# One block instead of four: a hybrid S4D, attention and mixture-of-experts layer whose stages wait only for each other's semaphores

## The edit

All four stages are emitted into one block. Each stage is now a set of functions, one for each engine, called in order on that engine. The drains, the clearing and the barrier between stages are gone; a single clearing stands at the end. Semaphores of ended stages are used again from the value they had reached. Where a stage needs what an earlier one wrote, it waits for that stage's semaphore: the queue engine waits for `slots_written` after it has loaded its tile numbers, TensorE for the shared expert's last addition and the tile list, VectorE for the tile list. GpSimd no longer waits at the end of a stage for its own scatters to land. The shared stage continues the attention stage's routing program, and its scatter of the third group comes right behind the attention stage's work on GpSimd and the statistics of the last two token tiles. Its buffers lie behind those of attention, so that they share no words.

The diff without changes of indentation, and without the many lines in which `sem` became `sem.sem` and a count gained `sem.base`:

```diff
-def front_stage(nc, t):
-    with ExitStack() as ctx:
-        sem = stage_semaphores(nc, ctx, "c_")
+def front_stage(nc, t, signals):
+    sem = signals.named("c_")
...
+    def slots_written(sp):
         sp.wait_ge(emptied, 16)
         sp.wait_ge(filled, 16 * NE)
+        route.sent_all(sp, NGRP)
+    def shared_added(eng):
+        eng.wait_ge(merged, NG + 2)
+    def tiles_listed(eng):
+        eng.wait_ge(listed, 1)
...
             route.dispatch(pool, g)
-        route.sent_all(pool, NGRP)
...
 def shared_stage
-        HF = t.arena[:, 0:2 * MT * BANK]
+    large = t.arena[:, attention.free:attention.free + 4 * MT * BANK]
+    HF = large[:, 0:2 * MT * BANK]
-        route = route_program(nc, t, sem, at[:, 6 * NE + SLOTS * (NE + 2):])
-        route.first, route.sent_first = first, SENT_IN_ATTENTION
+    route, batches = attention.route, attention.batches
...
     def gpsimd(pool):
         pool.wait_ge(var, 1)
         nc.gpsimd.tensor_tensor(m.rstd, m.vareps, t.MHALF, ALU.pow).then_inc(rstd, 1)
-        route.clear(pool)
         for g in range(SENT_IN_ATTENTION, NGRP):
-            if g >= first:
-                pool.wait_ge(rows_set, g - first + 1)
             route.dispatch(pool, g)
-        route.sent_all(pool, NGRP)
     def tensor(pe):
+        attention.added_all(pe)
+        for c in range(NB - TPB * 2, NB - 1):
+            batches.landed(pe, c)
         for g in range(NG):
...
 def routed_program
-    def sync(sp):
+    def sync(sp, ready):
             sp.load(regs, t.TILE[0:1, k, :])
+            if first:
+                ready(sp)
             for i in range(tiles_of(last)):
                 sp.dma_start_transpose(XST[i], tiles[mine[i]])
...
 def attention_stage
     def sync(sp):
         sp.dma_start(t.dram["spread"] ...)            # three constant tables
-        routed.sync(sp)
+        front.tiles_listed(sp)
+        routed.sync(sp, front.slots_written)
     def gpsimd(pool):
+        front.shared_added(pool)
         nc.gpsimd.memset(...)                         # eight buffers, then the masks
     def tensor(pe):
+        front.shared_added(pe)
+        front.tiles_listed(pe)
         routed.tensor(pe)
...
 def build
-        front_stage(nc, t)
-        attention_stage(nc, t)
-        shared_stage(nc, t, "g", ROUTED_IN_ATTENTION)
-        last_stage(nc, t, store=...)
+        front = front_stage(nc, t, signals)
+        attention = attention_stage(nc, t, signals, front)
+        shared = shared_stage(nc, t, signals, "g", attention)
+        last = last_stage(nc, t, signals, shared, ...)
+        block = ctx.enter_context(nc.Block())
+        @block.sync
+        def _(sp):
+            front.sync(sp)
+            attention.sync(sp)
+            shared.sync(sp)
+            last.sync(sp)
...
```

More of the change, by code:

```diff
@@ L93, in rows_of, with __init__, clear, new @@
     return m
[L96 to L108, removed]
+class Signal:
+    def __init__(self, handle, base):
+        self.sem, self.base = handle, base
+class Signals:
+    def __init__(self, nc, ctx):
+        self.nc, self.taken, self.spent = nc, [], []
+        def clear():
+            nc.clear_and_free_semaphores(self.taken)
+            nc.all_engine_barrier()
+        ctx.callback(clear)
+    def new(self, name):
+        handle = self.nc.alloc_semaphore(name=name)
+        self.taken.append(handle)
+        return Signal(handle, 0)
+    def named(self, prefix):
+        return lambda name: self.new(prefix + name)
+    def again(self, prefix):
+        def take(name):
+            return self.spent.pop(0) if self.spent else self.new(prefix + name)
+        return take
+    def retire(self, *ended):
+        for signal, count in ended:
+            self.spent.append(Signal(signal.sem, signal.base + count))
 def weight_jobs(t):
@@ L854, in front_stage, with norm_offsets @@
-    t.ROWS = t.late_rows
+                    ins = tt_(res, res, rn, ALU.add)
+                link(ins)
+            tiles = tiles_of(g)
+            for i in range(tiles.start, tiles.stop):
+                ins = dve.bn_stats(t.RSTATS[:, i, :], t.RES[:, i, :])
+            link(ins)
+            norm_statistics(dve, link, t.RSTATS[:, tiles, :], rows_of(t.NRM, tiles.start, tiles.stop)).then_inc(var.sem, 1)
+        m = rows_of(t.NRM, 0, NT)
+        def norm_offsets(g):
+            s = tiles_of(g)
+            dve.wait_ge(rstd.sem, rstd.base + g + 1)
+            stt(m.nmr[:, s], m.mean[:, s], -1.0, m.rstd[:, s], ALU.mult, ALU.mult).then_inc(nmr.sem, 1)
@@ new lines, in row_lows, with choose, order, split_step @@
+        def row_lows(g):
+            s = tiles_of(g)
+            dve.wait_ge(row_high.sem, row_high.base + g + 1)
+            tt_(ROWS[:, s, D:2 * D], XN[:, s, :], ROWS[:, s, 0:D], ALU.subtract).then_inc(rows_set.sem, 1)
+        def choose(g):
+            route.logits(dve, g, ps[7])
+            route.select(dve, g)
+        def order(g):
+            route.positions(dve, g, ps[7][:, P:2 * P])
+            route.place(dve, g)
+        def split_step(g):
+            dve.wait_ge(down_mm.sem, down_mm.base + g + 1)
+            dve.wait_ge(high.sem, high.base + g + 1)
+            tt_(H16[:, g % 2, 1], HF[:, g % 2], H16[:, g % 2, 0], ALU.subtract).then_inc(split.sem, 1)
@@ new lines, in merge_step @@
+        def merge_step(g):
+            dve.wait_ge(down_mm.sem, down_mm.base + g + 3)
+            res = t.RES[:, GT * g:GT * g + GT, :]
+            stt(res, ps[4 + g % 2].rearrange("p (j d) -> p j d", d=D), 1.0 / WS, res, ALU.mult, ALU.add).then_inc(merged.sem, 1)
+        products(0, 0)
+        products(0, 1)
+        x_statistics(3)
+        split_low(range(12, 16))
+        x_offsets(3)
+        products(1, 0)
+        products(1, 1)
+        statistics(0)
+        split_low(range(16, 18))
@@ new lines, in vector @@
+        offsets(0)
+        products(2, 0)
+        split_low(range(18, len(jobs)))
+        products(2, 1)
+        scale(0)
+        statistics(1)
+        residual_statistics(0)
+        offsets(1)
+        products(3, 0)
+        norm_offsets(0)
+        products(3, 1)
+        scale(1)
+        row_lows(0)
+        statistics(2)
+        residual_statistics(1)
+        offsets(2)
+        choose(0)
+        norm_offsets(1)
+        scale(2)
+        order(0)
+        statistics(3)
+        row_lows(1)
@@ new lines, in vector @@
+        residual_statistics(2)
+        offsets(3)
+        split_step(0)
+        norm_offsets(2)
+        scale(3)
+        residual_statistics(3)
+        row_lows(2)
+        choose(1)
+        order(1)
+        norm_offsets(3)
+        for g in range(1, NG):
+            group = g // 2 + 1
+            if g % 2 == 1 and g > 1 and group < NGRP:
+                choose(group)
+            split_step(g)
+            if g == 1:
+                row_lows(3)
+            merge_step(g - 1)
+            if g % 2 == 1 and g > 1 and group < NGRP:
+                order(group)
+                if group == NGRP - 1:
+                    tile_list(t, dve, link, E8, LISTS, ends_set, listed)
@@ L857, in tile_list @@
+    part.ended_late = [
+        *((job_in[i], 16 * len(range(i, len(jobs), NS))) for i in range(NS)), (job_high, len(jobs)), (job_low, len(jobs)),
+        (up_mm, MT * NG), (hidden, MT * NG + MT), (split, NG + 2), (high, NG), (primed, 1), (down_mm, NG + 2),
+        (merged, NG + 2), (rows_set, NGRP), *((turned[g], 16 * GRP) for g in groups[1:]), (emptied, 16),
+        (ends_set, 1), (filled, 16 * NE), (listed, 1)]
+    return part
 def tile_list(t, dve, link, E8, LISTS, ends_set, listed):
@@ L865, in tile_list @@
     link(tt(COUNT, last, t.BASE[0:1, 0, :], ALU.subtract))
-    dve.tensor_copy(t.ENDS, last).then_inc(ends_set, 1)
+    dve.tensor_copy(t.ENDS, last).then_inc(ends_set.sem, 1)
     link(ts(TILES, COUNT, TS - 1.0, 1.0 / TS, ALU.add, ALU.mult))
@@ L906, in route_program @@
     PK = small[:, 3 * GRP:5 * GRP].rearrange("p (k t) -> p k t", k=2)
-    ROWI = t.ROWS.bitcast(I32)
+    ROWI = rows.bitcast(I32)
     xs = t.dram["slots"]
@@ L963, in largest @@
     def largest(dve, g):
-        dve.wait_ge(logits_read, g - part.first + 1)
+        dve.wait_ge(logits_read.sem, logits_read.base + g - part.first + 1)
         first_of_largest(dve, O12[:, 0], M1)
@@ L980, in positions @@
     def positions(dve, g, bank):
-        dve.wait_ge(rank_mm, g - part.first + 1)
+        dve.wait_ge(rank_mm.sem, rank_mm.base + g - part.first + 1)
         base = t.BASE[:, g, :]
@@ L1318, in routed_program @@
     turned, target_in = [sem(f"turned{i}") for i in range(UN)], [sem(f"target_in{i}") for i in range(UN)]
-    y_out = [sem(f"y_out{i}") for i in range(4)]
+    y_out = [t.signals.new(f"{tag}_y_out{i}") for i in range(4)]
     up_mm, hidden, high, split, down_mm, y_set = (sem(n) for n in (
@@ new lines, in last_stage, with sync, gpsimd, tensor @@
+def last_stage(nc, t, signals, shared, store):
+    sem = signals.again("sg_")
+    routed = routed_program(nc, t, "g", sem, None)
```

(358 more changed lines are left out.)

2448 lines of the change are left out of this document (1058 added, 1390 removed).

## The program it belongs to

```python
x = L0_attn_a_x                                   # (16, 256, 128) fp32, 4096 tokens
x = x + s4d(layernorm(x))                         # long convolution by FFT, then layernorm
x = x + ffn(layernorm(x))
x = x + attention(layernorm(x))                   # 16 heads of 8, causal, ALiBi
x = x + ffn(layernorm(x))

def ffn(x):                                       # 8 experts, top 2, hidden 512, and one shared expert
    logits = x @ gate_w + gate_b
    top_w, top_i = top_k(logits, 2)
    combine = sum(softmax(top_w)[:, :, None] * one_hot(top_i, 8), axis=1)
    for e in range(8):
        out += combine[:, e:e+1] * (gelu(x @ w1[e] + b1[e]) @ w2[e] + b2[e])
    return out + gelu(x @ ws1 + bs1) @ ws2 + bs2
```

## The kernel as it stood

| what | us |
|---|---|
| median of 3 runs | 901.05 (900.11 to 901.35) |
| span of the profiled execution | 899.3 |
| busy: PE, DVE, ACT, POOL | 633.2, 635.0, 445.1, 456.7 |
| front stage: VectorE's last instruction starts; PE's first matmul of the routed experts | 208.44; 256.15 |
| attention: VectorE's last instruction starts; PE's first matmul of the shared expert | 673.44; 688.44 |
| shared expert: VectorE's last addition starts | 744.63 |
| last stage: PE's first matmul of the routed experts | 755.04 |

### Its profile

The page is one execution under the profiler, slowest core; times in us unless marked ns, Lnnn a source line. Parts: engine busy times, 40 slices in busy tenths (PEclk is TensorE's granted clock), DMA queues, the critical chain, the costliest instruction groups (busy, mean ns, idle before and its releaser), DMA issues. The chain is left out here.

```text
span 899.3 us, 21979 instructions
## 1 busy us (share of the span) xinstructions
PE 633.2 (70%) x7826; PEld 468.5 (52%) x7826; DVE 635.0 (71%) x1395; ACT 445.1 (49%) x873; POOL 456.7 (51%) x569
## 2 busy tenths in 40 slices
PE   0197973882059999324799998998963795999950
PEld 0073432562049999312566665665641564998850
DVE  6989988681048888387677777877741972888855
ACT  5632167670035555271766665665642242555534
POOL 1126767887637777510002222554573881677760
PEclk9978997896579999755899999999985997999985
DMA  9510001432134563242121322332111412454418
GB/s 287 132 37 1 0 0 45 83 80 58 44 60 90 102 93 84 85 162 60 45 83 50 91 73 73 78 105 74 49 36 37 80 34 48 84 97 93 93 27 281
DMA packets 131850, 70.51 MB, mean 78 GB/s; under 512 B 89535, under 2 KB 118725, under 8 KB 131746
## 3 DMA queue, kind: packets, MB, share of 16 engines
q1 hardware_dynamic: 121042, 50.46, 23.8%
q0 software_dynamic: 9088, 16.88, 6.9%
q10 hardware_dynamic: 1616, 1.77, 0.7%
HBM read 26.61 MB, written 30.50 MB: 64 GB/s over the span
## 5 line engine op out<-in xcount | busy, mean ns | idle before, releaser
L1437 ACT ACTIVATE ARENA<-banks,ARENA 128x256 f32<-128x256 f32 x312 | 122.2, 474 | 104.2 <-PE banks L1400 86.7
L2150 DVE TENSOR_REDUCE ARENA<-banks 128x4 f32<-128x1024 f32 (+1 forms) x128 | 122.7, 959 | 46.7 <-PE banks L1891 45.4
L1398 PE MATMUL banks<-ARENA,W1H 128*128 128x256 f16 x312 | 87.1, 279 | 65.3 <-DMA ARENA<-slots 58.2
L2072 ACT ACTIVATE ARENA<-banks 128x1536 f32<-128x1536 f32 x64 | 92.8, 1450 | 58.2 <-PE banks L1919 58.2
L1412 PE MATMUL banks<-W2L,ARENA 128*128 x624 | 110.8, 220 | 3.2 <-DVE ARENA L1450 2.4
L1414 PE MATMUL banks<-W2H,ARENA 128*128 x624 | 110.2, 219 | 0.0
L1413 PE MATMUL banks<-W2H,ARENA 128*128 x624 | 110.1, 219 | 0.0
L1388 POOL DMA_INDIRECT expert_out_g<-ARENA x78 | 80.6, 1034 | 47.7 <-issue 25.8
L1388 POOL DMA_INDIRECT expert_out_f<-ARENA x78 | 80.0, 1026 | 37.5 <-issue 25.8
L1471 DVE TENSOR_TENSOR ARENA<-ARENA 128x1024 f16<-128x1024 f32 x78 | 95.6, 1226 | 2.7
L1000 POOL DMA_INDIRECT slots<-ARENA,PLACE x64 | 77.6, 1212 | 28.4 <-issue 20.4
(11 more groups left out here) (312 smaller groups left out, 1812.0 us busy)
## 6 DMA issues: line engine op xcount, KB each, us to landing
spread<-ARENA SPq DMA_DIRECT2D x96, 64.0 KB, 2.1
ARENA<-expert_out_f SPq DMA_DIRECT2D x8, 512.0 KB, 7.4
ARENA<-spread SPq DMA_DIRECT2D x16, 256.0 KB, 3.0
ARENA<-spread SPq DMA_DIRECT2D x32, 128.0 KB, 3.0
ARENA<-expert_out_g SPq DMA_DIRECT2D x8, 512.0 KB, 7.3
XT<-in_w SPq DMA_DIRECT2D x10, 256.0 KB, 7.7
slots<-EMPTY SPq DMA_DIRECT2D x16, 129.0 KB, 4.5
ARENA<-in_w SPq DMA_DIRECT2D x8, 256.0 KB, 6.8
```

The lines of the kernel that those rows point to most:

```text
L1398: pe.matmul(out, t.W1H[:, e, ms], XST[i][:, 0], start=True, stop=False)
L1437: ins = nc.scalar.activation(HF[i % 2][:, m], UP[i % 2][:, m], ACT.Gelu, bias=BIAS[i % 4][:, m:m + 1], scale=1.0 / WS)
L2072: nc.scalar.activation(PR[x % 2], t.psum_all[:, 5:8, :], ACT.Exp, scale=1.0 / LOGIT).then_inc(exps, 1)
L2150: dve.tensor_reduce(MX[:, G // 2, tile, :, :, G % 2].rearrange("p s a -> p a s"), src, AX.X, ALU.max).then_inc(m_red, 1)
```

## Timing with the edit

The edit saved 2.7% of the run time.

The changed kernel took 878.04 us (median of 4 runs, 874.9 to 878.74) where the kernel before took 901.2 (median of 4 runs, 900.11 to 903.09): a ratio of 0.9732, with a 95% interval of 0.9715 to 0.9749. The profiled span went from 899.3 to 877.0 us; the profiled execution of the changed kernel was the slowest of its four.

A forecast was written before the change was run, and what follows sets the result against it. Bound, where the change acts, by GpSimd's scatters and the block ends behind them, not the compute engines. 8.8 + 15.3 = 24.1, plus about 1 for TensorE's clock: 901.05 - 25 = 876 us, range 869 to 882.

The forecast's parts named there:

- The first place: Front to attention: first transposing read no longer waits for tile numbers, constant tables and cleared buffers; 8.8 us off the path.
- The second place: Attention to shared: GpSimd's 11.97 us idle before the root of the last two tiles goes; root and scatters about 11.5 earlier.
- The third place: Shared to last: scatters end near 734.8, experts' first read near 737 rather than 752.30; 15.3 us earlier, second place included.
- the danger that the forecast named: All 32 scatters fall together with VectorE's copies, taking 97 us instead of 58.2, ending near 915; chance of slower 0.03.
- The shared expert just in time: Shared expert's matmuls start near 681 instead of 688.44, its last addition near 737 instead of 744.63, not holding up the experts.
- about 1 for matmuls that start the last stage with TensorE's clock less fallen: Start of last stage: TensorE's clock has fallen less when its matmuls begin, adding about 1 us of gain.

## Review

### Why the prediction was right, and which term failed

The forecast was 876 us, and the kernel took 878.04. The main cause is the end of the blocks. At three places (front stage to attention, attention to shared expert, shared expert to last stage) a chain that sets when the next stage starts, GpSimd's scatter of token rows (its "sends") and the transposing reads behind it, had to pass a drain, a clearing and a barrier. With the three block ends put back into the changed kernel, the semaphores left uncleared, it took 901.23 us, beside 902.03 for the kernel before: the whole gain was gone.

- **The first place, forecast at 8.8 us.** The attention stage's first read came 11.02 us behind the last send's end before and 1.51 after, so 9.5. The forecast allowed 2.09 for the send to land, the time of an expert's row write, and counted it from the send's end; the send lands 2.29 after its start, which is 1.33 after its end. With this one block end put back the kernel took 887.84 us, 9.8 more than the changed kernel, so the whole wait is in the time.
- **The second place, forecast at 11.5 us.** GpSimd's reciprocal square root for the last two token tiles (the root), which stands ahead of the sends, came 11.4 us closer behind VectorE's last statistics, and the sends went with it.
- **The third place, forecast to bring the second and third together to 15.3.** The last stage's first read came 25.0 us earlier and attention's 10.0, so they gained 15.0. Of the sends' earlier start, 0.6 us was lost again between the root and the last send. A send takes 0.96 us where nothing slows it and up to 2.87 beside VectorE's casts and subtractions; 15 of the 32 took over 1.2 us in either kernel, and their sum grew only from 47.3 to 48.2 us. So the danger that the forecast named, all 32 slowed in this way, did not come. The Trainium skill, "GPSIMD Engine Reference", section 1 (Specifications), says that GpSimd shares its SBUF interfaces with VectorE and contends with VectorE instructions that take two inputs from SBUF, among others. The trace agrees: the send at 678.81 took 2.73 us beside a subtraction of two SBUF tensors that ran from 678.42 to 680.71.
- **The shared expert just in time.** The forecast put its last addition level with the last stage's first read. It ended at 727.36, and the read went out at 727.33. The sends led, as the read still had to land: with the third group's sends held 9.5 us, and the shared expert left where it was, the kernel took 884.4 us, 6.4 more, and the read came 6.3 us behind the last addition. But the margin is small. With the first block end alone put back, the shared expert took 58.5 us from its first matmul to the end of its last addition instead of 55.9, ended 5.0 us behind the read, and led.
- **The step that failed: "about 1 for matmuls that start the last stage with TensorE's clock less fallen".** TensorE idled 5.2 us ahead of the last stage instead of 10.5, but its granted clock was 0.50, the lower level of 1.2 GHz, once it began, and its first matmuls took 0.39 to 0.42 us each as before. From the start of its first matmul there to the start of the last write of an expert's rows it took 118.6 us in both kernels, so the term was worth nothing. The first row is a window of the kernel before, the others are windows of the kernel after (us, length, busy time and instructions of PE, PEld, DVE, ACT and POOL, granted clock, DMA share, GB/s):

```profile
752.00:757.00 5.00, 1.96 (x10) 1.40 (x11) 0.30 (x2) 0.00 (x0) 0.00 (x0) 0.50 0.33 55
...
727.00:732.00 5.00, 0.21 (x2) 0.15 (x3) 0.66 (x3) 0.00 (x0) 0.00 (x0) 0.84 0.20 37
732.00:737.00 5.00, 5.00 (x25) 3.57 (x24) 0.74 (x2) 1.57 (x4) 0.00 (x0) 0.50 0.40 72
```

  The forecast also had nothing for two losses. The first read took 4.33 us to land where it had taken 2.62, so 1.7 was lost. Another 1.0 went behind the last write of an expert's rows (23.3 earlier there, 22.3 in the span), 0.8 of it behind VectorE's last addition; its cause is open. Up to that read the gain was 25.0 us where the terms ahead of the clock's summed to 24.1, so the missing 1 and these two losses are what put the time above the forecast.

That the stages could do without a barrier is in line with the Trainium skill, "DMA: Bandwidth & Descriptors", section "Two DMAs through the same engine are not ordered": what orders a read behind a write is the completion semaphore, whose full count means that the data has landed. In the trace the last send of the front stage lands at 240.88 + 2.29 = 243.17, and the read that waits for it is issued at 243.35.

What a block's end costs could be split by a run in which the five engines only met at a semaphore at the three places, without drain, barrier or clearing. It took 887.25 us. The waits at the three places sum to 28.96 us in the kernel before, 26.48 with the block ends but without the clearing, 13.65 with the meeting alone, and 3.18 in the changed kernel. So about half of the gain (12.8 of 25.8 us by these waits; 14.0 of 23.2 by the times) is what a block's end takes beyond a meeting, and most of the rest is what a meeting makes wait: three constant tables and the tile numbers at the first place, transposes still landing at the second.

### What to carry to other kernels

Read the gap between two stages from the last thing that truly must be finished to the first that needs it, on the engine that leads, and sum these gaps; here that gave the gain to within 2 us. Here a block's end cost its own instructions, and nearly as much again in independent work that had to queue behind it (tables, tile numbers) or to land before it (transposes). Before crediting the gain to the engine that starts earlier, hold the one you think leads, and see whether the end moves; and look in each run's trace which engine came last, as a small change can let another lead.

### What the hardware showed that was not expected

The last stage's first transposing read took 4.33 us to land in the changed kernel, and the next one 2.29 us to issue, where the kernel before had 2.62 and 1.20. With a bare meeting of the five engines ahead of it, which put it 1.0 us further behind the last send, it took 2.57. With the third group's sends held, the second read took 4.48.

The slow reads fell together with a packet of the DMA queue that the profile calls "instruction". In the changed kernel one of 0.02 MB started at 729.34, as the second read was being issued, and took 1.17 us; the first two rows are all that its queues moved from 729 to 731 us. The last row is the kernel before from 752 to 755 us, while its first read was under way; no such packet was there.

```profile
q1 hardware_dynamic: 579, 0.07, 24.5%
q8 instruction: 1, 0.02, 3.6%
...
q1 hardware_dynamic: 714, 0.13, 22.6%
```

With the sends held such a packet started at 737.50, inside the slow read, and with the bare meeting none fell on the first read. Of the changed kernel's 78 transposing reads of slots, 19 took over 1.3 us to issue, and in 17 of these a packet of that queue was under way; of the other 59 in 5. That the packet is the cause, and not a companion, no run tested.

A bare meeting of five engines was nearly free in itself: at the third place the read came 2.54 us behind the last send's end, against 1.51 with no meeting and 5.50 with a block's end (without clearing). Of those 2.54 us, 0.96 is the queue's loading of tile numbers behind the meeting.
